# Sorting all tokens into one set of 39 expert tiles instead of two sets of 23

### What does this kernel compute?

```python
logits = x @ Wg + bg
topk_vals, topk_idx = top_k(logits, 2)
topk_w = softmax(topk_vals)
h = x @ W1[e] + b1[e]            # 128 -> 512, for the token's experts e
a, g = split(h, 2)
y[e] = (silu(a) * g) @ W2[e] + b2[e]
out = x_residual + sum_over_two(topk_w * y[e])
```

### What does the change do?

All 4096 pairs now go to one array in HBM with a fixed region of 2048 rows for each expert. Half A's pairs fill a region from its start, half B's follow directly behind them, so that a slot needs no knowledge of tile counts. In all, 39 tiles suffice. Nine tiles (2 * 8 - 7) are always full of half A's pairs alone; they form the first stretch of the pipeline, which is drained. Behind it come the placement of the other thirty tiles, the weights and biases of the experts for half B, and then a second stretch of thirty tiles. A tile starts at a computed row, so each is loaded by a DMA of its own with an address that SyncE reads. The four quarters of the tokens are loaded, added and turned back together at the end, with the loads shared by SyncE's and ScalarE's queues.

```diff
+FULL = 2 * NTH - (E8 - 1)
+TILES = 2 * NT + E8 - 1
+PARTS = ((0, FULL), (FULL, TILES))
+INDEXED = (0, FULL, FULL + 8, FULL + 20, TILES)
 ...
+            def load_rows(stretch):
+                first, end = PARTS[stretch]
+                sp.wait_ge(placed, stretch + 1)
+                for q, tiles in enumerate(BATCHED):
+                    if not first <= tiles[0] < end:
+                        continue
+                    at_row = [sp.value_load(tile_row[0:1, n:n + 1], min_val=0, max_val=SLOTS - P) for n in tiles]
+                    if tiles[0] == first:
+                        sp.wait_ge(rows_sent[stretch], 16 * 2 * NTH)
+                    for n, r in zip(tiles, at_row):
+                        sp.dma_start(rows[:, n], rows_hbm[bass.ds(r, P)]).then_inc(rows_in[q], 16)
 ...
-            load_y(0)
-            store(0)
-            store(1)
-            load_y(1)
-            store(2)
-            store(3)
+            results_stored(sp)
+            load_y(sp, 0)
+            load_y(sp, 2)
+            for s in range(NS):
+                store(s)
 ...                                              (TensorE)
-            for m in range(2 * TILES + DOWN_LAG):
 ...
+            for stretch, (first, end) in enumerate(PARTS):
+                for m in range(first, end + DOWN_LAG):
+                    if up_at(stretch, m):
+                        for q in gathered_at(m):
+                            gather(q)
+                        up(m)
+                    if turned_at(stretch, m):
+                        turn_act(m - TURN_LAG)
+                    if down_at(stretch, m):
+                        down(m - DOWN_LAG)
+                if stretch == 0:
+                    turn_weights(1)
+                    expert_biases(1)
+            for s in range(NS):
+                turn_back(s)
 ...                                              (VectorE)
             pick_second(1)
-            gathered_low(0)
             weigh(1)
             place_slots(1)
+            gathered_low(0)
 ...
+            for stretch, (first, end) in enumerate(PARTS):
+                for m in range(first, end + 1):
+                    if stretch and m == first:
+                        gathered_low(gathered_at(m)[0])
+                    if m < end:
+                        biased_hidden(m)
+                    if m > first:
+                        gated_act(m - 1)
+                    if first < m < end:
+                        for q in gathered_at(m):
+                            gathered_low(q)
+                    if m in (1, FULL + 1):
+                        index_rows(stretch)
+                    if m in INDEXED[2:4]:
+                        index_rows(INDEXED.index(m))
+                if stretch == 0:
+                    place_other_tiles()
+                    combine(1)
+                    add_biases(1)
+            for s in range(NS):
+                wait(dve, emptied(("cb", 1, s)))
+            for s in range(NS):
+                add_y(s)
```

In the slot computation six small VectorE operations (counts in whole tiles, and their running sum) are replaced by one addition of the region's start. `place_other_tiles` is new:

```diff
+            def place_other_tiles():
+                c = compared[:, 0:2 * E8, 0:E8].rearrange("p k e -> p e k")
+                settle(dve.tensor_tensor(share, chosen_of[0], chosen_of[1], ALU.add))
+                settle(dve.tensor_scalar(share, share, 1.0 / P, None, ALU.mult))
+                settle(dve.tensor_tensor(c, ..., ALU.is_gt))
+                settle(dve.tensor_reduce(whole, c, AX.X, ALU.add))
+                settle(dve.tensor_tensor(whole, whole, taken, ALU.subtract))
+                sums_before(whole)
+                settle(dve.tensor_tensor(share, taken, ahead, ALU.subtract))
+                settle(dve.scalar_tensor_tensor(out=origin[:, 0:E8], ...))
+                experts_of(*PARTS[1])
+                rows_of(*PARTS[1])
```

More of the change, by code:

```diff
@@ L55 @@
 NTH = NT // 2
-TILES = 2 * NTH + E8 - 1
-SLOTS = TILES * P
-BATCHES = -(-TILES // TPS)
+FULL = 2 * NTH - (E8 - 1)
+TILES = 2 * NT + E8 - 1
+PARTS = ((0, FULL), (FULL, TILES))
+REGION = T
+LATE_ROWS = (TILES - FULL) * P
+SLOTS = E8 * REGION + LATE_ROWS
+PAD_ROWS = SLOTS // 16
+BATCHED = [range(first, min(first + TPS, end)) for start, end in PARTS for first in range(start, end, TPS)]
+INDEXED = (0, FULL, FULL + 8, FULL + 20, TILES)
 TURN_LAG, DOWN_LAG = 3, 5
@@ L61, with up_at, turned_at, down_at @@
 RING_Y = 16
-BIAS_AT, FINISH_AT = 8, 15
 EPS_LIN = 1e-15
 BIG = -3.0e38
[L67 to L74, removed]
 def gathered_at(m):
-    return [q for q in range(2 * BATCHES) if max(0, first_tile(q) - 2) == m]
+    return [q for q, tiles in enumerate(BATCHED) if max(tiles[0] - 2, 0 if tiles[0] < FULL else FULL) == m]
+def up_at(stretch, m):
+    return PARTS[stretch][0] <= m < PARTS[stretch][1]
+def turned_at(stretch, m):
+    return PARTS[stretch][0] + TURN_LAG <= m < PARTS[stretch][1] + TURN_LAG
+def down_at(stretch, m):
+    return PARTS[stretch][0] + DOWN_LAG <= m < PARTS[stretch][1] + DOWN_LAG
 def psum_groups():
@@ L270, in build @@
         b1 = at("b1", 6208, E8, 2 * DFF)
-        rows = [at("rows0", 10304, TILES, ROW), at("rows1", 13344, TILES, ROW)]
+        rows = at("rows", 10304, TILES, ROW)
         hb = at("hb", 16448, 3, 2 * DFF)
@@ L275, in build @@
         actT = at("actT", 19520, 3, 2, P)
-        y_in = at("y_in", 20288, 2, NTH, P)
+        y_in = [at(f"y_in{i}", (4160, 5184, 20288, 21312)[i], 2, TPS, P) for i in range(NS)]
         ys = at("ys", 22336, RING_Y, P)
@@ L288, in build @@
         lower = at("lower", 43408, E8, E8)
[L289 to L303, removed]
+        numbers = at("numbers", 43472, 32)
+        token = at("token", 43504, NT)
+        picked = at("picked", 43520, 2, NTH, E8)
+        slots = at("slots", 43648, NTH, E8)
+        both = at("both", 43712, 2, NTH, E8)
+        slot_f = at("slot_f", 43840, 2, NTH)
+        slot = at("slot", 43856, 2, 2, NTH, dtype=I32)
+        chosen_of = [at(f"chosen_of{i}", 43888 + 8 * i, E8) for i in range(2)]
+        share = at("share", 43904, E8)
+        whole = at("whole", 43912, E8)
+        ahead = at("ahead", 43920, E8)
+        behind = at("behind", 43928, E8)
+        taken = at("taken", 43936, E8)
+        region = [at(f"region{i}", 43944 + 8 * i, E8) for i in range(2)]
+        origin = at("origin", 43960, E8 + 1)
+        tile_expert = at("tile_expert", 44000, TILES)
+        tile_index = at("tile_index", 44040, TILES, dtype=I32)
+        tile_row = at("tile_row", 44080, TILES, dtype=I32)
+        tile_row_f = at("tile_row_f", 44120, TILES)
+        y_row = at("y_row", 44160, TILES, dtype=I32)
+        y_weight = at("y_weight", 47632, TILES)
+        is_first = at("is_first", 47672, TILES)
+        y_row_f = at("y_row_f", 47712, TILES)
+        compared = at("compared", 47752, TILES - FULL, E8 + 1)
         routing = at("routing", 46352, 9, NT, E8)
@@ L411, in build @@
         rows_sent = [sem(f"rows_sent{g}") for g in range(2)]
-        rows_in = [sem(f"rows_in{q}") for q in range(2 * BATCHES)]
+        rows_in = [sem(f"rows_in{q}") for q in range(len(BATCHED))]
         rows_indexed = sem("rows_indexed")
@@ L419, in build @@
         y_added = sem("y_added")
-        rows_hbm = [nc.dram_tensor(f"rows_hbm{g}", (SLOTS, ROW), F32, kind="Internal").ap() for g in range(2)]
+        rows_hbm = nc.dram_tensor("rows_hbm", (SLOTS, ROW), F32, kind="Internal").ap()
         y_hbm = nc.dram_tensor("y_hbm", (2 * T, P), F32, kind="Internal").ap()
@@ L426, in y_slot_uses, with indexed @@
             return m // RING_Y + 1
+        def indexed(m):
+            return sum(m >= first for first in INDEXED[:-1])
         def normed(stage, s):
@@ L448, in by_image, with results_stored, load_y @@
             return p[:].rearrange("p (n b) -> p b n", b=B)
+        def results_stored(eng):
+            for i in range(RING_Y):
+                last = TILES - 1 - i
+                eng.wait_ge(y_sent[last % RING_Y], 16 * y_slot_uses(last))
+        def load_y(eng, s):
+            for k in range(2):
+                first = k * T + s * SEG
+                eng.dma_start(y_in[s][:, k], y_hbm[first:first + SEG].rearrange("(t p) c -> p t c", p=P)).then_inc(y_in_sem[s], 16)
         def load_x(eng, piece):
@@ L474, in _ @@
             sp.dma_start(bg[:], a["bg"].partition_broadcast(P)).then_inc(dma["prep"], 16)
-            for g in range(2):
-                sp.dma_start(rows_hbm[g], a["pad"]).then_inc(dma["pad"], 16)
+            for r in range(0, SLOTS, PAD_ROWS):
+                sp.dma_start(rows_hbm[r:r + PAD_ROWS], a["pad"]).then_inc(dma["pad"], 16)
             wait(sp, filled(("kv", 0, B - 1)))
@@ L656, in send_row @@
             def send_row(g, k, t):
-                pool.indirect_dma_start(rows_hbm[g], bass.IndirectOffsetOnAxis(ap=slot[:, g, k, t:t + 1], axis=0),
+                pool.indirect_dma_start(rows_hbm, bass.IndirectOffsetOnAxis(ap=slot[:, g, k, t:t + 1], axis=0),
                                         xn_tm[:, NTH * g + t], None, bounds_check=SLOTS - 1,
@@ L679, in _ @@
             pool.wait_ge(tokens_numbered, 1)
```

(93 more changed lines are left out.)

125 lines of the change are left out of this document (37 added, 88 removed).

### What did one profiled run look like?

How to read it: one execution, slowest core, us unless ns; L and a number is a source line. 1 busy time by engine, 2 the same in 40 slices (tenths; PEclk the granted TensorE clock), 3 DMA queues, 4 the chain that set the end, 5 groups by cost and what they waited for, 6 DMA issues and landing times.

```text
span 540.5 us, 9308 instructions
## 1 busy us (share of the span) xinstructions
PE 477.0 (88%) x3138; PEld 418.4 (77%) x3138; DVE 322.9 (60%) x807; ACT 222.3 (41%) x568; POOL 233.0 (43%) x198
## 2 busy tenths in 40 slices
PE   3999999999999999998988896996996678999851
PEld 2699999995899999965877665896895555888641
DVE  5955672475457653677456688346374475777622
ACT  1660001553530005345664448814603133666541
POOL 2505774800027752712362156306055077666470
PEclk9999999999999999997997798999997569999895
DMA  8900004000000003302000000000132313313113
GB/s 309 290 17 1 1 1 147 1 1 0 1 1 2 1 1 118 116 2 86 1 1 1 1 1 0 1 2 1 39 154 63 99 45 92 109 32 100 65 34 117
DMA packets 22526, 27.79 MB, mean 51 GB/s; under 512 B 4795, under 2 KB 19137, under 8 KB 22032
## 3 DMA queue, kind: packets, MB, share of 16 engines
q1 hardware_dynamic: 18224, 22.00, 12.8%
q0 software_dynamic: 2560, 4.47, 2.5%
q10 hardware_dynamic: 1696, 0.72, 0.5%
HBM read 21.87 MB, written 9.33 MB: 58 GB/s over the span
## 4 chain that ended last, share of the span: by engine, by line
PE 78%; DVE 8%; ACT 6%; issue 3%; DMA 2%; DVEq 1%; POOL 0%; SPq 0%; POOLq 0%; ACTq 0%
PE bank L763 20%; PE bank L855 4%; PE bank L726 4%; PE bank L856 4%; PE bank L857 4%; PE bank L1208 3%; PE bank L732 3%; PE bank L826 3%; PE bank L1075 3%; PE bank L1060 3%; PE bank L800 3%; PE bank L710 3%; PE bank L776 2%; PE bank L751 2%; ACT xn_tm L1345 2%
## 5 line engine op out<-in xcount | busy, mean ns | idle before, releaser
L545 POOL TENSOR_TENSOR ring<-band,pw 128x640 f32<-128x640 f32 x54 | 85.0, 1599 | 108.8 <-PE bank L763 91.5
L763 PE MATMUL bank<-ring,G 128*128 128x128 f32 x960 | 107.5, 275 | 0.0
L763 PEld LDWEIGHTS bank<-ring,G 128*128 128x128 f32 x960 | 107.4, 192 | 0.0
L545 DVE TENSOR_TENSOR ring<-band,pw 128x640 f32<-128x640 f32 x42 | 58.5, 1427 | 12.5 <-PE bank L763 12.5
L675 POOL DMA_INDIRECT y_hbm<-ys,y_row x46 | 46.3, 1007 | 26.9 <-issue 16.2
L658 POOL DMA_INDIRECT rows_hbm<-xn_tm,slot x32 | 31.8, 993 | 47.4 <-DVE slot L2079 38.2
L2161 DVE TENSOR_TENSOR hb<-bank,b 128x512 f32<-128x512 f32 x46 | 31.7, 690 | 24.3 <-PE bank L857 20.5
L1251 ACT ACTIVATE A<-bank 128x512 f32<-128x512 f32 x12 | 7.2, 597 | 92.0 <-PE bank L763 92.0
L1550 ACT ACTIVATE sil<-hb 128x256 f32<-128x256 f32 x46 | 19.2, 418 | 42.0 <-DVE hb L2161 42.0
L855 PE MATMUL bank<-W1l,gh 128*128 x46 | 24.5, 532 | 6.2 <-DVE gl L2151 4.8
L1208 PE MATMUL bank<-W,actT 128*128 x184 | 29.0, 284 | 0.1
(11 more groups left out here) (279 smaller groups left out, 1118.8 us busy)
## 6 DMA issues: line engine op xcount, KB each, us to landing
rows_hbm<-in_pad SPq DMA_DIRECT2D x2, 1518.0 KB, 9.6
rows<-rows_hbm SPq DMA_DIRECT2D x10, 264.0 KB, 4.1
W1r<-in_W SPq DMA_DIRECT2D x8, 256.0 KB, 2.8
b<-in_b SPq DMA_DIRECT2D x1, 2048.0 KB, 7.1
y_in<-y_hbm SPq DMA_DIRECT2D x8, 256.0 KB, 3.8
band<-in_band SPq DMA_DIRECT2D x4, 480.0 KB, 7.8
band<-in_band SPq DMA_DIRECT2D x1, 1920.0 KB, 7.8
W<-in_W SPq DMA_DIRECT2D x1, 1024.0 KB, 5.1
```

The costliest lines, as they stand in the source:

```text
L545: return eng.tensor_tensor(ring[:, (layer * NG + g) % RING].rearrange("p k (c w) -> p k c w", c=GC), band[:, g].unsqueeze(2).to_broadcast( ...
L763: ins = pe.matmul(p[:, i * P:(i + 1) * P], G[:, g, kh * B:kh * B + P], ring[:, (layer * NG + g) % RING, kh], start=(kh == 0), stop=(kh == ...
```

### What were the times without the change?

| what | value |
|---|---|
| executions | 540.66, 544.33, 546.56 us |
| the profiled execution's own time | 542.35 us |
| its span in the trace | 540.5 us |
| PE busy | 477.0 us (88%) |
| DVE busy | 322.9 us (60%) |
| POOL busy | 233.0 us (43%) |
| ACT busy | 222.3 us (41%) |

### What did the forecast say?

From 427 us the expert tiles were taken to set the chain, about 1.5 us each. Of 9.5 us won by the last result, the tail returns 4.4 and 0.5, net 4.7: 539.8 us expected, 534 to 547.

### Did it help?

The kernel now needs 0.93% less time.

The changed kernel takes 538.35 us (median of 20 executions), the one before 542.51 us (20 executions): a ratio of 0.9907, 95% interval 0.9884 to 0.9929, so by the medians 4.2 us or 0.8% less. The ratio compares fast executions alone and is not the quotient of the two medians, which would be 0.992. The profiled execution took 538.77 us, and its span is 537.0 us.

A forecast was written before the change was run, and what follows sets the result against it.

The forecast's parts named there:

- Seven tiles at 1.53 us each, 10.7 us: Expert tile stream: removing seven tiles saves 10.7 us, at 1.53 us each between the up-projections at 458.51 and 499.74.
- The pause at 500 to 506 us in mid-stream goes, the tail gives 4.9 back: Tile stream and end: the two-quarter pause goes; loading two more quarters costs about 4.4 us, adds and stores 0.5.
- Half B's rows are sent 3.8 us earlier: Half B's sends, before the second stretch: moved 3.8 us earlier, the last at 449, landed near 451.5.
- The tenth tile starts at 460 us: Start of the second stretch: the tenth tile starts at about 460, where before the twelfth was running.
- some two microseconds: Half A's placement, before about 419 us: some two microseconds more of small VectorE work, otherwise nothing that matters changed.
- What the second stretch waits for: Gap before the tenth tile: some 23 small placement operations, ready near 452, then row loads, biases and the split.
- 2 us for a low clock in the first tiles: Start of the second stretch: TensorE idles ahead of it, so a low clock costs the first tiles 2 us.
- The last result is scaled near 511, against 520.30: End of the tile stream: last up-projection starts at 506.7, last result scaled near 511 against 520.30, 9.5 us won.
- The way to the other side: row loads come too slowly: Second stretch: thirty row loads lag the tiles; with longer low clock 12 us more, 551 us; slower by over 1%: 0.16.

### Why was the prediction right, and where its terms were off?

Measured were 538.35 us, 4.2 us less than before, where 539.8 and 4.5 less had been forecast. The main cause is the one that was named: seven of 46 tiles are gone. With seven empty tiles added to the changed kernel it took 550.29 us, 1.6% more than the kernel before the change, so that the whole gain and more is theirs. All else that the change does costs about 8 us on balance. That the sum came so close is partly luck: it left out 1.6 us of a cost that it had named, and it took off too much, by 1.2 us, for the stretch behind the tenth tile.

- *Seven tiles at 1.53 us each, 10.7 us.* Right in size, and by luck as exact as it is. The rate was read off one tile wrong: the matmul at 499.74 in the chain belongs to the thirty-eighth tile, not to the thirty-ninth, which starts at 500.87, so that the stretch gives 26 tiles at 1.58. The seven tiles added to the changed kernel took 10.7 us themselves, from 506.93 to 517.62; another 2.0 us were lost ahead of them, where VectorE waited 0.99 us for the last row loads. In the old kernel with the mid-stream pause moved to the end, the stream from the twelfth tile on ran at 1.54 us a tile; in the changed kernel it runs at 1.59.
- *The pause at 500 to 506 us in mid-stream goes, the tail gives 4.9 back.* Right. With that part alone put into the old kernel the stream became 5.2 us shorter and the tail 4.7 us longer, and the time did not change (ratio 1.0001). In the changed kernel the tail grew by 5.1 us; with two quarters left out of it it was 4.2 us shorter.
- *Half B's rows are sent 3.8 us earlier.* Right in size: they started 6.23 us behind the rank matmuls and before the change 10.36 us, so 4.1 earlier. But it bought nothing. With half of these sends left out the tenth tile started 30.53 us behind the first, as it did with all of them (30.52).
- *The tenth tile starts at 460 us.* It started at 462.0, and the gap is not the reason: from the first tile to the tenth it took 30.5 us, where the forecast has 30.8 (460 less 429.22). The first tile itself came 2.3 us later than before the change (431.50 against 429.22), for which the forecast had not allowed. Of these 0.6 us are drift before the change acts. The other 1.6 us are the small VectorE operations of half A's placement; the prediction had spoken of "some two microseconds" of them and then not put them into the sum, and that is a step that failed. They delay the masks that TensorE waits for: with 12 of them moved into idle time, half B's rank matmuls came 1.9 us sooner, although the kernel as a whole was not measurably faster.
- *What the second stretch waits for.* Named rightly as placement, row loads, biases and split. The placement, 20 small operations and not the 23 of the forecast, took 6.1 us and ended at 452.9, within a microsecond of the forecast 452. Behind it two paths are tied, the biases (done at 459.9) and four addresses and four loads (6.3 us). With the biases moved elsewhere the tenth tile came only 0.2 us sooner and the kernel took 544.41 us.
- *2 us for a low clock in the first tiles.* This step failed too: those tiles lost nothing. From 460 us on the clock was 1.00, and from the tenth tile to the last were 45.5 us, where the forecast has 46.7 (44.7 and the 2). The low clock, 0.63, fell on the bias matmuls, which took 5.68 instead of 3.67 us, and it cost the gap next to nothing there, since the row loads end as late (in an execution in which they took 6.63 us, the gap was 0.9 us longer). Only with the biases moved out of the gap did the first tiles meet the low clock (0.50), and their first eight periods took 13.0 instead of 11.9 us.
- *The last result is scaled near 511, against 520.30.* The 520.30 is the last but one; the last was scaled at 521.27 before and at 512.69 after, 8.6 us sooner instead of the 9.5 of the forecast.
- *The way to the other side: row loads come too slowly.* It did not happen, but for one wait of VectorE of 0.82 us. A batch of four takes SyncE 4.5 us (the first loads of two batches start at 455.31 and 459.84), and TensorE uses up four tiles in 6.3.

The up-projections of the thirty-eighth and the thirty-ninth tile in TensorE's timeline before the change:

```profile
499.50 0.48 PE L855 MATMUL bank<-W1l,gh 128*128 x1
500.87 0.48 PE L855 MATMUL bank<-W1l,gh 128*128 x1
```

The prediction's arithmetic has slips of a few tenths: 29 times 1.53 is 44.4 and not 44.7, and 520.30 less 511 is 9.3 and not 9.5, so its own terms give 4.4 us rather than 4.7 or the 4.5 of its last line.

Together, from the traces: 1.6 (half A's placement) + 3.8 (first tile to twelfth, where the new gap lies) + 5.1 (tail) - 5.2 (pause) - 9.5 (twelfth tile to last: seven tile periods less, 10.8 us, of which the others lose 1.3 again) is -4.2 us, and with 0.6 of drift it is, but for rounding, the -3.5 us of the two spans.

How short the gap would be with a quicker placement was not tried. That the placement leads it is read from the chain of waits: both paths behind it, the biases and the row loads, start where it ends, at 452.9. That a shorter placement would shorten the gap is argued; the rows, which land near 453.6, would soon be the next thing waited for.

The small operations of VectorE in the placement are dear for their size: 0.16 us for 128x8 elements and 0.44 for 128x270. The Trainium skill says that such operations pay a fixed cost per instruction (VectorE: DVE Perf Modes, the section on the TRN2 errata); these two durations agree, since 34 times the elements take 2.8 times as long.

### What carries over to other kernels?

Before the difference of two intervals is divided by the number of pieces that are gone, look at what else lies in them: from the tenth tile on the old kernel took 12.2 us longer than the new one even without its pause. Seven tile periods were 10.8 of that; 2.8 belonged to bias additions that had only been moved elsewhere, and 1.3 were lost again in the new stream. Count the pieces by the listed events, not by a chain of waits that shows some of them. Compare traces by intervals between events that both have, not by absolute times. Where a wait is spoken of, list every path that ends there: here sends, placement, biases and addresses all ended within a few microseconds, and taking away the sends or the biases alone gained nothing. Moving work from mid-stream to the end is a gain only if the tail has room for it, and behind a pause in which TensorE idles the next matmuls may run at the lower clock. Here that made eight bias matmuls 2.0 us longer, and it cost the kernel little only because another path ended as late.

### What did the runs show of the hardware?

- SyncE needed 0.55 us to read one address into a register, and four reads stood one behind the other (455.77 to 457.98).
- Eight bias matmuls took 3.67 us at a granted clock of 1.00, 5.68 at 0.63 and 6.63 at 0.53; TensorE had worked 0.71 of the 5 us ahead of them in the second case and 0.48 of 5 in the third.
- A row DMA of 66 KB landed 1.9 us after its issue (median of the thirty of the second stretch), and VectorE waited for them once, for 0.8 us. With 37 of them it waited once for 1.0 us.
- A practically unchanged part of the program, the first 390 us, ended between 386.9 and 392.8 us in eight profiled executions.
